# Loading the later weights behind the first B rows, with a new order of work and almost no products of zeros

## The chip, the cores and the metric

The kernel runs on all 8 cores of one Trainium2 chip, four cores to a die. Every core computes 4 of the 32 sequences, with its own copy of all weights, and no core waits for another. The metric is the device time of the slowest core in microseconds (us).

## The reference

The input `x` has 32 sequences of 128 tokens with 128 features. Two residual blocks follow each other:

```
x = x + mamba(moe8(x, cond))          # first half
x = x + moe15(attention(x, bias, mask, null key and value))   # second half
```

- `moe8`: 8 experts of width 64 (gate, up and down products, leaky ReLU), the two best of each token, and one shared pair of experts. The router sees a second input per sequence (`cond`).
- `mamba`: layer norm; a product with `in_proj` that gives `u` and `res`; a causal convolution of 4 taps over `u`; SiLU; products that give `dt`, `B` and `C`; softplus; then the selective scan with 16 states per channel, `h[t] = exp(delta[t]·A)·h[t-1] + delta[t]·B[t]·u[t]`, `y[t] = sum over states of C[t]·h[t]`; the gate by SiLU of `res`; and `out_proj`.
- `attention`: layer norm, 16 query heads of width 64, one shared key and value, a bias of 16x128x128 that is the same for all sequences, a causal mask, a mask of the keys and one null key; `Wo`; layer norm.
- `moe15`: 15 experts of 128x128 and a shared one, three best of each token.

All of it is in float32.

## The kernel before, in words

**Stages and groups.** The program of a core is cut into stages: `set` (constants and preparation), `mix` (moe8), `pre` (all of mamba ahead of the scan), `scan`, `prj` (layer norm and q, k, v), `att`, `ffn` (moe15). The 4 sequences are dealt into groups: all stages but `att` have group 0 (sequence 0), group 1 (sequences 1 and 2) and group 2 (sequence 3); `att` takes the sequences one by one. A stage is cut into items: `scan.t9/1:2` is item t9 of the stage scan for group 1, with its result in PSUM bank 2.

**The order is written out by hand.** The table `ORDER` has one list of items for each engine. Each engine runs its list strictly in that order, and each item first waits for the semaphores of what it reads. So an item whose input is late holds up all that stands behind it in the list. For TensorE (PE) the table also names the banks; the function `take` (called at the start of every PE item) waits until the bank's last user has been read.

**Products of zeros.** A suffix such as `~13` in the PE list puts 13 products of zeros (bf16, 128x256, line 1347, `stay_awake`) ahead of the item, into the item's own bank. They compute nothing; TensorE has one of two clocks, 1.2 and 2.4 GHz, and they are there to fill its idle stretches. The kernel has 101 of them: 12 in the first stage and 89 between the end of the first scan and the end of the last.

**The scan.** For each of the 16 states: `b` on GpSimd (POOL, line 583) multiplies `du` by the state's row of B, which it needs on all 128 partitions; `a` on ScalarE (ACT, line 708) makes the decays in PSUM banks 0 and 1 by turns; `h` on VectorE (DVE, line 942) runs the recurrence in place in one of 6 slots of `chain`; `t` on PE (line 1200) transposes it; `r` on DVE (line 953) adds it, times C, to `acc`. POOL may be 6 states ahead (slots), ACT 2 states (banks).

**How B's rows come.** B comes out of a product as `bc_t` (item `pre.bc`, copied by ACT, line 677). SyncE (SP) stores it to DRAM (`scan.save`, line 502), waits for the store, and loads it back four states at a time, each row to all partitions (`scan.rows0` to `rows3`, line 507). Group 0 has its first four states in another way, from `pre.bw`. `scan.b0/1`, the first of group 1, waits for `scan.rows0/1`.

**The DMA queue.** All transfers are issued by SP. The dictionary `loads` lists the inputs in the order of issue (line 496): heads of x and router weights, `w_gu` in two parts, convolution, `w_down`, `in_t`, `small`, x of sequences 1 to 3 (`x_t`), x again in the other layout (`x_n`), `out_t`, `w_qkv`, null key, `rows`, masks, `bias` (1 MB), `w_o` (0.5 MB), and the expert weights `f_w2` and `f_w1` (1 MB each) with two small ones. None of them waits for anything but the masks. The B rows come behind all of these.

**Bias.** The attention bias is negated by ACT (`set.bias`, line 620, one instruction over 2048 columns) and then masked by POOL (line 562). ACT needs a table for each family of functions: exp and log share one, SiLU is in another; a change of table is an ACT_TABLE_LOAD of its own.

Of the kernel before, what the change touches and what calls it, by code (L numbers as in the profile page):

```python
# [54 lines left out]
scan.t11/0:2 mix.moe/2:3 scan.t12/0:7 scan.t13/0:5 scan.t14/0:2 scan.skip/1:4 scan.t15/0:6~3 scan.gT/0:7~11
mix.xnT/2:5 scan.op/0:2~3 scan.t0/1:6 scan.t1/1:3~2 pre.u/2:7 pre.r/2:5 scan.t2/1:2 scan.t3/1:4 pre.r/1:6
scan.t4/1:3 scan.t5/1:2 scan.t6/1:4 pre.bc/2:3~2 scan.t7/1:6 scan.t8/1:5 scan.t9/1:2 scan.t10/1:7~13 prj.xT/0:4
pre.d/2:6 prj.k/0:3 prj.q0/0:5 scan.skip/2:4 scan.t11/1:2~4 prj.v/0:7 prj.q1/0:4 scan.t12/1:5 scan.t13/1:4~7
scan.t14/1:2~7 prj.q2/0:5 prj.q3/0:3 scan.t15/1:4~2 att.S0/0:6,2 pre.bct/2:5 scan.gT/1:3 att.S1/0:4,7 scan.op/1:3
scan.t0/2:6 scan.t1/2:2~8 scan.t2/2:3~2 prj.xT/1:5~9 prj.v/1:4~6 prj.k/1:7 prj.q0/1:5 scan.t3/2:6 prj.q1/1:4  # L60
scan.t4/2:2 scan.t5/2:7 att.t0/0:5 att.t1/0:3 prj.q2/1:4 prj.q3/1:5 scan.t6/2:6 att.S0/1:2,4 att.t2/0:7 att.t3/0:3
scan.t7/2:5 att.o0/0:6 scan.t8/2:7 scan.t9/2:2 att.o1/0:3 att.S1/1:5,7 att.S0/2:4,2 scan.t10/2:5 scan.t11/2:6
scan.t12/2:3 att.wo/0:7 scan.t13/2:5 att.t0/1:6 scan.t14/2:4~7 scan.t15/2:2~3 att.S1/2:3,0 att.t1/1:1 att.t2/1:7
# [1376 lines left out]
```

## Time and profile before

| what | value |
|---|---|
| three runs | 185.66, 186.75, 183.21 us; median 185.66 |
| profiled execution | 185.2 us; its slowest core (0) has a span of 183.4 us |
| spans of the cores | 177.3 to 183.4 us |
| busy on core 0 | PE 164.1 us (89%), DVE 139.6 (76%), ACT 127.7 (70%), POOL 65.5 (36%) |
| products of zeros | 101, 15.7 us of PE |
| DMA | 10.89 MB |
| chain that ended last | PE 49%, DVE 15%, ACT 14%, issue 10%, DMA 6%, POOL 3% |

The span is from the first to the last instruction of a core; the 1.8 us around it belong to the execution. The times of the chain are shares of the span, followed back from the last instruction. PEclk is the clock that was granted to TensorE: 1.00 is 2.4 GHz, 0.50 is 1.2 GHz. Times below are from the start of the core's span.

### The profile page before, as it was taken

The page shows a single profiled execution, that of the slowest core. Times are in us where ns is not written, and L with a number is a line of the kernel's source. Part 1 is how long each engine was busy: PE and PEld are TensorE (multiplying, and loading weights), DVE is VectorE, ACT ScalarE, POOL GpSimd, SP SyncE. Part 2 cuts the span into 40 slices and gives each one's busy share as a digit, 9 for nine tenths or more (in the row PEclk, how much of TensorE's full clock was granted, in tenths as well). Part 3 has the DMA queues.
Part 4 walks back from the last instruction along what each step waited for, and adds up shares of the span by engine and source line. Part 5 has one row for each costly group of instructions (what it writes and reads, how often), then busy time and mean ns, then how long its engine had stood idle before and what let it go on. Part 6 is the DMA issues. An engine that isn't in the chain of part 4 may idle for free.

```text
span 183.4 us, 4134 instructions; the slowest of 8 cores (177.3 to 183.4 us)
## 1 busy us (share of the span) xinstructions
PE 164.1 (89%) x1175; PEld 134.9 (74%) x1175; DVE 139.6 (76%) x498; ACT 127.7 (70%) x406; POOL 65.5 (36%) x86
## 2 busy tenths in 40 slices
...
GB/s 90 274 250 250 368 170 8 166 5 0 4 81 302 81 0 0 0 121 113 2 0 5 0 0 4 2 2 0 4 0 4 4 0 0 4 0 0 4 44 15
DMA packets 5533, 10.89 MB, mean 59 GB/s; under 512 B 812, under 2 KB 2439, under 8 KB 5128
## 3 DMA queue, kind: packets, MB, share of 16 engines
...
q8 instruction: 10, 0.16, 0.4%
...
## 4 chain that ended last, share of the span: by engine, by line
PE 49%; DVE 15%; ACT 14%; issue 10%; DMA 6%; POOL 3%; DVEq 0%; POOLq 0%; ACTq 0%
PE bank L1065 25%; DVE chain L942 6%; ACT bank L708 5%; DMA rows_w<-b_dram 4%; PE bank L1264 4%; DVE sc L990 4%; PE bank L1254 3%; POOL chain L583 3%; PE bank L1273 3%; DVE acc L953 3%; PE bank L1200 2%; PE bank L1245 2%; ACT sc L750 2%; PE bank L1347 1%; ACT L605 1%
## 5 line engine op out<-in xcount | busy, mean ns | idle before, releaser
L583 POOL TENSOR_TENSOR chain<-du,rows_w 128x256 f32<-128x256 f32 (+1 forms) x48 | 42.3, 911 | 51.3 <-DVE du L934 35.5
L942 DVE TENSOR_TENSOR_SCAN chain<-bank,chain 128x256 f32<-128x256 f32 (+1 forms) x48 | 40.3, 857 | 4.2 <-POOL chain L583 3.2
L708 ACT ACTIVATE bank<-delta,small 128x127 f32<-128x127 f32 (+1 forms) x96 | 34.5, 398 | 12.6 <-DVE chain L942 9.2
L1200 PE MATMUL bank<-ident,chain 128*128 128x128 f32 x128 | 23.5, 309 | 10.2 <-DVE chain L942 4.9
L953 DVE SCALAR_TENSOR_TENSOR acc<-bank,bct,acc 128x256 f32<-128x256 f32 x64 | 28.4, 473 | 1.1 <-PE bank L1200 0.5
L1200 PEld LDWEIGHTS bank<-ident,chain 128*128 128x128 f32 x128 | 16.1, 156 | 17.4 <-DVE chain L942 8.7
L591 POOL TENSOR_TENSOR sc<-sc,den 128x512 f32<-128x512 f32 x16 | 16.7, 1051 | 25.5 <-DVE den L997 25.4
L750 ACT ACTIVATE sc<-sc,neg_max 128x129 f32<-128x129 f32 x64 | 24.9, 400 | 0.0
L796 ACT ACTIVATE fh<-bank,small 128x128 f32<-128x128 f32 (+1 forms) x48 | 17.5, 399 | 9.1 <-PE bank L1065 8.9
L1029 DVE SCALAR_TENSOR_TENSOR x_n<-bank,cw_ffn,x_n 128x128 f32<-128x128 f32 x60 | 18.5, 346 | 6.6 <-PE bank L1065 4.2
L1065 PE MATMUL bank<-xf_t,f_w 128*128 128x128 f32 (+1 forms) x96 | 19.7, 317 | 0.0
L1065 PE MATMUL bank<-f_w,fh 128*128 128x128 f32 x120 | 19.2, 280 | 0.0
L990 DVE CUSTOM_DVE_ANT_0 sc<-bank,bias,vn 128x128 f32<-128x128 f32 x64 | 18.3, 348 | 1.1 <-PE bank L1245 1.1
L1065 PEld LDWEIGHTS bank<-f_w,fh 128*128 128x128 f32 x120 | 16.4, 191 | 1.5 <-issue 0.8
L1347 PE MATMUL bank<-zero_col 128*128 128x256 bf16 x101 | 15.7, 294 | 0.9 <-DVE zero_col L806 0.9
L1065 PEld LDWEIGHTS bank<-xf_t,f_w 128*128 128x128 f32 x96 | 14.1, 191 | 2.2 <-issue 1.6
L1065 PE MATMUL bank<-head,w_gu 128*128 128x128 f32 (+1 forms) x60 | 14.6, 402 | 0.0
L912 DVE TENSOR_TENSOR q_t<-q_t,bank 128x256 f32<-128x256 f32 (+2 forms) x15 | 6.8, 471 | 8.7 <-PE bank L1065 8.6
L1065 PEld LDWEIGHTS bank<-head,w_gu 128*128 128x128 f32 x60 | 11.7, 256 | 1.5 <-issue 0.5
L750 ACT ACTIVATION_READ_ACCUMULATOR sc<-sc,neg_max 128x1 f32 x64 | 12.7, 198 | 0.0
L1347 PEld LDWEIGHTS bank<-zero_col 128*128 128x128 bf16 x101 | 10.5, 105 | 2.4 <-DVE zero_col L806 0.9
L1065 PE MATMUL bank<-x2n_t,w_qkv 128*128 128x128 f32 (+1 forms) x54 | 9.7, 316 | 0.2 <-ACT acc L712 0.2
...
## 6 DMA issues: line engine op xcount, KB each, us to landing
f_w<-in_f_w SPq DMA_DIRECT2D x2, 1024.0 KB, 13.7
rows_w<-b_dram SPq DMA_DIRECT2D x4, 512.0 KB, 10.1
...
bias<-in_bias SPq DMA_DIRECT2D x1, 1024.0 KB, 10.9
...
w_o<-in_w_o SPq DMA_DIRECT2D x1, 512.0 KB, 12.2
...
```

The costliest lines, as they stand in the source:

```text
L583: pool.tensor_tensor(place, du[:, at], rows_w[:, at, s, :].unsqueeze(2).to_broadcast([P, n, DI, P]), ALU.mult).then_inc(*pool_scan.done(it ...
L591: pool.tensor_tensor(p, p, den[:, g % 2, quad].unsqueeze(2).to_broadcast([P, 4, P]), ALU.mult).then_inc(*pool_att.done(item, g))
L708: ins = act.activation(wide[:, :, h, 1:], delta[:, at, h, 1:], ACT.Exp, scale=a_neg[:, h, s:s + 1])
L750: ins = act.activation(sc[:, g % 2, h, :], sc[:, g % 2, h, :], ACT.Exp, bias=neg_max[:, g % 2, h:h + 1], scale=-1.0, accum_out=den[:, g % ...
L796: act.activation(hidden, psum(g, "ffn", f"z{e}")[:, 0:n * P], ACT.Relu, bias=b1).then_inc(*act_ffn.done(item, g))
L942: dve.tensor_tensor_scan(slot(s, g), bank[s % DECAYS][:, 0:n * DI * P], slot(s, g), 0.0, ALU.mult, ALU.add).then_inc(*dve_scan.done(item, g))
L953: dve.scalar_tensor_tensor(out=acc[:, b, :], in0=psum(g, "scan", f"t{s}")[:, i * DI * P:(i + 1) * DI * P], scalar=bct[:, b, s:s + 1], in1= ...
L990: ins = dve.tensor_tensor_reduce(out=sc[:, g % 2, h, 0:P], in0=psum(g, "att", item)[:, (h % 4) * P:(h % 4 + 1) * P], in1=bias[:, h, :], sc ...
L1029: dve.scalar_tensor_tensor(out=x2_n[:, b, :], in0=psum(g, "ffn", f"y{e}")[:, i * P:(i + 1) * P], scalar=cw["ffn"][:, b, e:e + 1], in1=x2_n ...
L1065: return pe.matmul(o, lhsT, rhs, start=True, stop=True)
L1200: ins = pe.transpose(seq(o, j), seq(slot(s, g), j), ident[:])
L1347: pe.matmul(o[:, 0:2 * P], zero_col[:].to_broadcast([P, P]), zero_col[:].to_broadcast([P, 2 * P]), start=True, stop=True)
```

## The change

Four things change; the arithmetic stays as it is.

1. **Loads.** `x_t` moves up behind `gu1`; `null_k` moves behind the masks. Seven loads leave the dictionary `loads` for a new one, `later`, and are issued by items `set.*` of SP's list: `qkv` and `bias` ahead of `scan.save/0`, the other five (2.5 MB: `f_w2`, `eb2`, `w_o`, `f_w1`, `sb2`) between `scan.rows2/1` and `scan.rows3/1`.
2. **Order and banks** of PE, ACT, DVE and POOL are new.
3. **Zeros**: 9 ahead of `mix.lg/0` (7 before), 6 ahead of `mix.mA/0` (5 before), none anywhere else.
4. On ACT `set.aneg` comes early and `set.bias` behind `pre.bc/0`; on POOL `set.bias` moves out of group 1's scan into group 2's.

```diff
@@ ORDER["PE"], two lines of it
-mix.lg/0:2~7 mix.mA/0:3,4~5 mix.wB/0:5 mix.mB/0:6,7 mix.mC/0:2,3 mix.wA/0:6 set.cv0/0:7 set.cv1/0:2 mix.moe/0:3
+mix.lg/0:2~9 mix.mA/0:3,4~6 mix.wB/0:5 mix.mB/0:6,7 mix.lg/1:2 mix.mC/0:3,6 mix.wA/0:7 set.cv0/0:2 set.cv1/0:3
...
@@ ORDER["SP"]
-scan.save/0 scan.rows1/0 scan.rows2/0 scan.rows3/0 scan.save/1 scan.rows0/1 scan.rows1/1 scan.rows2/1 scan.rows3/1
-scan.save/2 scan.rows0/2 scan.rows1/2 scan.rows2/2 scan.rows3/2 ffn.fin/1 ffn.fin/0 ffn.fin/2
+set.qkv/0 set.bias/0 scan.save/0 scan.rows1/0 scan.rows2/0 scan.rows3/0 scan.save/1 scan.rows0/1 scan.rows1/1
+scan.rows2/1 set.f_w2/0 set.eb2/0 set.w_o/0 set.f_w1/0 set.sb2/0 scan.rows3/1 scan.save/2 scan.rows0/2 scan.rows1/2
+scan.rows2/2 scan.rows3/2 ffn.fin/1 ffn.fin/0 ffn.fin/2
...
             "gu0": (w_gu[:, 0:2], gu[:, 0:2]),
             "gu1": (w_gu[:, 2:5], gu[:, 2:5]),
+            "x_t": (head[:, first:], A["head"][:, first:]),
             "conv_w": (conv_row[:], A["conv_w"]),
...
-            "x_t": (head[:, first:], A["head"][:, first:]),
...
-            "qkv": (w_qkv[:, 0:NH * DH + 3 * DH], A["qkv"]),
-            "null_k": (null_k[:], A["null_kv"][0:1, :].to_broadcast([P, DH])),
             "rows": (rows[:], A["rows"].to_broadcast([P, DH + NH + ED])),
             "mask0": (mask_u8[0:1, :], A["mask"]),
             "mask1": (mask_u8[64:65, :], A["mask"]),
+            "null_k": (null_k[:], A["null_kv"][0:1, :].to_broadcast([P, DH])),
+        }
+        later = {
+            "qkv": (w_qkv[:, 0:NH * DH + 3 * DH], A["qkv"]),
             "bias": (bias[:], A["bias"]),
             "w_o": (w_o[:], A["w_o"]),
...
+                def setup(item, g):
+                    sp.dma_start(*later[item]).then_inc(loaded[item], 16)
+
...
-                todo = {"scan": scan, "ffn": ffn}
+                todo = {"set": setup, "scan": scan, "ffn": ffn}
```

The engines' lists at the places that matter, as instructions (in the changed kernel all lines from 500 on are 6 higher: 1065 becomes 1071, 1200 becomes 1206).

PE, first stage, before. Rows on `head` alone are the router's logits (`mix.lg`, 8 columns), `head,w_gu` are gate and up, `ident,cw_mix` spreads the experts' weights, `conv_row,ones` spreads the taps, `w_down,q_t` is the down product `mix.moe/0`.

```order
L1347 MATMUL bank<-zero_col 128x256 x5
L1065 MATMUL bank<-head,w_gu 128x128 x4
L1065 MATMUL bank<-ident,cw_mix 64x128 x4
L1065 MATMUL bank<-head,w_gu 128x128 x6
L1065 MATMUL bank<-ident,cw_mix 64x128 x4
L1065 MATMUL bank<-conv_row,ones 128x512 x2
L1120 MATMUL bank<-w_down,q_t 128x128 x5
L1090 MATMUL bank<-head 128x8
L1091 MATMUL bank<-head 128x8
...
L1065 MATMUL bank<-head,w_gu 128x256 x4
```

And now:

```order
L1353 MATMUL bank<-zero_col 128x256 x6
L1071 MATMUL bank<-head,w_gu 128x128 x4
L1071 MATMUL bank<-ident,cw_mix 64x128 x4
L1071 MATMUL bank<-head,w_gu 128x128 x4
L1096 MATMUL bank<-head 128x8
L1097 MATMUL bank<-head 128x8
...
L1071 MATMUL bank<-head,w_gu 128x128 x2
L1071 MATMUL bank<-ident,cw_mix 64x128 x4
L1071 MATMUL bank<-conv_row,ones 128x512 x2
L1126 MATMUL bank<-w_down,q_t 128x128 x5
```

The logits of group 1 (two of the three pairs that stood behind `mix.moe/0`) now run in the middle of group 0's gate and up products.

ACT, from the SiLU of group 0 to its decays, before (`u_c` is `pre.su`, `bc_t` is `pre.bc`, `small` is `set.aneg`, `delta` is `pre.ab` and `pre.sp`, `rows_w` is `pre.bw`):

```order
15 L668 ACTIVATE u_c<-bank2,small 128x128 x2
16 L651 ACTIVATE q_t<-bank5 128x256
17 L620 ACTIVATE bias<-bias 128x2048
18 L651 ACTIVATE q_t<-bank7 128x2x256
19 L677 ACTIVATE bc_t<-bank2 40x128
20 L605 ACT_TABLE_LOAD
21 L612 ACTIVATE small<-small 128x32
22 L614 ACTIVATE small<-small 128x32
23 L686 ACTIVATE delta<-bank7 128x256
```

And now:

```order
17 L674 ACTIVATE u_c<-bank3,small 128x128 x2
18 L657 ACTIVATE q_t<-bank4 128x2x256
19 L611 ACT_TABLE_LOAD
20 L652 ACTIVATE pr_mix<-lg_mix 128x8
21 L683 ACTIVATE bc_t<-bank6 40x128
22 L626 ACTIVATE bias<-bias 128x2048
23 L692 ACTIVATE delta<-bank2 128x256
```

The bias has moved from ahead of `bc_t` to behind it, one `q_t` and the two `small` have moved up, and the table load and an exp of the router stand ahead of `bc_t`.

PE in the scan of group 1, before. `ident,chain` are transposes of the scan, `u_c,small` is `pre.bc/2`, `ident,y_n` is `prj.xT/0`, `bc_t,dtw` is `pre.d/2`, `x2n_t,w_qkv` are q and k of group 0.

```order
L1200 MATMUL bank<-ident,chain 128x128 x12
L1347 MATMUL bank<-zero_col 128x256 x13
L1200 MATMUL bank<-ident,chain 128x128 x4
L1210 MATMUL bank<-ident,y_n 128x128
L1169 MATMUL bank<-bc_t,dtw 128x128 x2
L1065 MATMUL bank<-x2n_t,w_qkv 128x128 x3
```

And now:

```order
L1206 MATMUL bank<-ident,chain 128x128 x20
L1156 MATMUL bank<-u_c,small 40x128 x2
L1216 MATMUL bank<-ident,y_n 128x128
L1071 MATMUL bank<-x2n_t,w_qkv 128x128 x6
L1206 MATMUL bank<-ident,chain 128x128 x4
L1175 MATMUL bank<-bc_t,dtw 128x128 x2
```

The zeros are gone, and six products of q now stand between the transposes of states 7 and 8. Near the end of group 2's scan, `att.S1/2` and `att.t1/1` have moved from behind the last transpose of the scan (`scan.t15/2`) to ahead of it. On ACT, `pre.r/1` (a SiLU) has moved from beside the SiLUs of group 2 to between the first two decays of group 2, with a table load on either side: 9 table loads in all, 7 before. On DVE, `mix.mC/2`, `scan.r4/0`, `mix.mA/2` and `scan.r5/0` now stand ahead of `scan.h9/0`, and `set.null` stands ahead of the second router.

## Rows read from the trace of the kernel before

**Rows 1.** The cores: span and mean granted clock of PE.

```profile
core 0: 183.4 us, clock 0.944
...
core 3: 177.4 us, clock 0.981
...
core 5: 177.3 us, clock 0.977
...
core 7: 181.3 us, clock 0.952
```

**Rows 2.** Busy time by stretch, core 0; the last three: clock, DMA share, GB/s.

```profile
core 0: us, PE busy (x) PEld busy (x) DVE busy (x) ACT busy (x) POOL busy (x), PEclk, DMA share, GB/s
13.00:23.10 10.10, 10.10 (x34) 8.85 (x34) 2.98 (x17) 2.36 (x8) 0.00 (x0) 0.50 0.91 297
...
60.00:78.00 18.00, 13.70 (x73) 11.56 (x72) 18.00 (x31) 14.48 (x32) 17.51 (x15) 0.72 0.05 14
78.00:100.00 22.00, 19.04 (x165) 15.58 (x164) 20.95 (x65) 14.34 (x53) 8.83 (x12) 1.00 0.16 50
100.00:117.00 17.00, 15.74 (x127) 11.62 (x124) 16.20 (x62) 17.00 (x64) 10.08 (x12) 1.00 0.00 1
...
123.00:181.00 58.00, 57.24 (x445) 48.55 (x445) 37.52 (x184) 42.61 (x149) 8.45 (x9) 1.00 0.02 5
```

**Rows 3.** Products of zeros alone, one stretch, core 0; first column PE busy.

```profile
78.00:100.00 22.00, 6.90 (x52) 4.96 (x51) 0.00 (x0) 1.00 0.16 50
```

**Rows 4.** Busy time of core 3 in the stretch of the start.

```profile
13.00:24.00 11.00, 11.00 (x69) 9.54 (x68) 7.04 (x39) 5.89 (x13) 0.00 (x0) 1.00 0.99 330
```

**Rows 5.** Timeline of SP, core 0: start, length of the issue, what was issued.

```profile
28.93 0.33 SPq L502 DMA_DIRECT2D b_dram<-bc_t  x1
...
49.09 4.28 SPq L507 DMA_DIRECT2D rows_w<-b_dram  x4
```

**Rows 6.** Timeline of SP, core 5.

```profile
23.81 0.32 SPq L502 DMA_DIRECT2D b_dram<-bc_t  x1
28.98 1.29 SPq L507 DMA_DIRECT2D rows_w<-b_dram  x3
```

**Rows 7.** DMA issues of core 0 (count, KB each, median us to landing).

```profile
f_w<-in_f_w SPq DMA_DIRECT2D x2, 1024.0 KB, 13.7
rows_w<-b_dram SPq DMA_DIRECT2D x4, 512.0 KB, 10.1
```

**Rows 8.** Timeline of core 0 around the start of group 1's scan.

```profile
53.52 0.69 DVE L934 TENSOR_TENSOR du<-delta,u_c 128x512 f32<-128x512 f32 x1
...
57.21 12.33 POOL L583 TENSOR_TENSOR chain<-du,rows_w 128x512 f32<-128x512 f32 x10 [8.90 <-DMA rows_w<-b_dram]
58.51 2.44 DVE L942 TENSOR_TENSOR_SCAN chain<-bank,chain 128x512 f32<-128x512 f32 x2 [2.51 <-POOL chain L583]
```

**Rows 9.** Timeline of ACT, core 0, ahead of group 0's scan.

```profile
26.09 0.38 ACT L651 ACTIVATE q_t<-bank 128x256 f32<-128x256 f32 x1
26.35 1.92 ACT L620 ACTIVATE bias<-bias 128x2048 f32<-128x2048 f32 x1
...
28.92 1.28 ACT L605 ACT_TABLE_LOAD   x1
30.21 0.23 ACT L612 ACTIVATE small<-small 128x32 f32<-128x32 f32 x1
...
30.61 0.37 ACT L686 ACTIVATE delta<-bank 128x256 f32<-128x256 f32 x1
```

**Rows 10.** Timeline of PE, core 0: zeros of the start, then group 1's scan.

```profile
3.87 1.25 PE L1347 MATMUL bank<-zero_col 128*128 128x256 bf16 x5
...
75.03 2.82 PE L1200 MATMUL bank<-ident,chain 128*128 128x128 f32 x12
```

**Rows 11.** Timeline of PE, core 0, where the last scan ends.

```profile
122.92 0.39 PE L1242 MATMUL bank<-key_mask,first_row 64*128 64x512 bf16 x2
...
124.14 1.09 PE L1254 MATMUL bank<-ident,sc 128*128 128x128 f32 x8
```

More of the change, by code:

```diff
@@ L55 @@
[L55 to L63, printed above, removed]
-scan.gT/2:5 att.t3/1:4 ffn.xfT/0:2 att.o0/1:6 scan.op/2:1 ffn.lg/0:7 ffn.z0/0:3 ffn.z1/0:5 ffn.z2/0:4 ffn.z3/0:2
```

134 lines of the change are left out of this document (72 added, 62 removed).

## The prediction, made before the changed kernel was timed

> **What bounds the kernel now.** I read the cores first [rows 1]: the metric is the slowest, core 0 with 183.4 us, while cores 3 and 5 run the same program in 177.4 and 177.3 us, so 6 us lie in what differs between cores. Then the busy times by stretch [rows 2]. From 60 to 117 us DVE is busy for 18.00 of 18, 20.95 of 22 and 16.20 of 17 us: the scans bind there, with ACT beside it from 100 us on (17.00 of 17). From 123 us to the end PE is busy for 57.24 of 58 us: the rest of attention and all of moe15 are bound by PE alone. Ahead of 30 us PE is the bound too: in the stretch from 13.0 to 23.1 us it has no idle time, and its clock is 0.50, that is 1.2 GHz. Core 3 did nearly the same stretch at 1.00 and got through 69 products in 11.0 us where core 0 got through 34 in 10.1 [rows 2, 4]. The timeline of SP shows what that costs: core 0 stores the first B at 28.93 us, core 5 at 23.81 [rows 5, 6], 5.1 us earlier.
>
> Two places belong to DMA. On core 5 the store of B waits behind the weights: issued at 23.81, and the loads that need it only at 28.98, 5.2 us later, against 1.4 on core 0, where the weights had landed by then. On core 0 group 1's scan waits for its rows: `du/1` is ready at 54.2 us (53.52 + 0.69), POOL starts at 57.21, released by the rows, and DVE stands idle for 2.51 us [rows 8]. These rows were issued at 49.09 [rows 5]; the first took 8 us.
>
> **The change, part by part.** The sum is made for core 0 of the profiled execution (185.2 us, of which 183.4 span).
>
> *Zeros ahead.* Five zeros fill the time from 3.87 us to the next product at some 4.9 [rows 10]: 0.21 us each. Three more are 0.6 us at most, and nothing if the head or `gu0` lands late. Two stand where the wait for the head hides one: I take **+0.4** (0 to +0.6).
>
> *x_t and the router.* `mix.lg/1` now runs inside group 0's products and needs `x_t`, which moves up behind `gu1`, the transfer that the products ahead of it need themselves; 192 KB at the 297 GB/s of [rows 2] are 0.65 us, and two pairs of products stand between. No stall: **0** (0 to +1). `w_down`, `in_t` and `small` land 0.65 us later and are read later than that.
>
> *Bias on ACT.* Ahead of `delta` (`pre.ab/0`, 30.61 us) on ACT the copy at 26.09 (0.26 to the next start) and both steps of `aneg` (30.21 to 30.61, 0.40) go; an exp of the router comes in, 0.2 to 0.3. The bias (1.92 us) stays ahead of it, the table load (1.28) too [rows 9]. So **−0.3** (−0.6 to 0). B's store gains no more, for its product is ready only just before.
>
> *First B rows ahead of 2.5 MB.* For core 0 nothing, its store waited 1.4 us already. For the warm cores up to 3.8 us of DMA wait, of which only the part counts that POOL does not cover; they don't set the metric: **0** (−1 to 0).
>
> *Group 1's rows.* They need `pre.bc/1`, behind `a11/0`, behind `h9/0`. Four DVE items have moved ahead of `h9/0`, but ACT's two table loads around `pre.su/1` cover them. The queue has nothing in front of these rows in either kernel; `rows0/1` lands as late as before, and whatever DVE gains ahead of 57 us it waits away. **0** (−1 to +3; the upper end is rival 3). `rows3/1` now stands behind 2.5 MB: at 297 GB/s 8.8 us more than the 63 us or so at which the fourth set landed, so 72 us. POOL needs it for its thirteenth product, 57.21 + 12 × 1.23 = 72.0 us [rows 8], and DVE for its own some us later. The cover is POOL's lead of up to six slots; without it the price is what lands beyond 72 us.
>
> *Later weights.* 72 us against a first use beyond 110 us: **0**.
>
> *The cold stretch at the start.* On core 0, 10.1 us at 1.2 GHz cost about 5 us of PE in a stage bound by PE; the difference in B's store, 5.1 us, agrees. In it lay all three router products (8 columns each), and the clock rose once gate and up of group 1 had run. In the changed list two of the three stand ahead of the convolution's products, so less of that kind lies behind them. My estimate is that the clock still falls, but comes back a third sooner: a third of 5 us is **−1.7**. The ends are core 3, which never fell (−5.1), and a fall that also takes what is now ahead (+1.5).
>
> *No zeros later.* From 78 to 100 us PE is busy for 19.04 us, 6.90 of them zeros [rows 2, 3]; the real work is 12.1 of 22 us. From 60 to 78 us it was cold for part of the time on all cores with DVE at 18.00 of 18, so there a cold PE costs nothing. Behind 78 us the zeros probably kept it warm. Without them it should fall at times; a cold stretch of 7 us does 3.5 us less work, and the slack of 9.9 us takes that, save where DVE waits for one product. Such a place is new: six products of q stand ahead of the transposes of state 8. Twelve transposes took 2.82 us cold [rows 10], so four transposes and the q products cost about 2 us more cold than warm. I take **+1.5** (0 to +6).
>
> *Table loads.* Two more on ACT, 2 × 1.28 = 2.6 us, at about 90 us, where DVE holds the lead and ACT has room: **0** (0 to +2.6).
>
> *The tail.* `att.S1/2` takes from 122.92 to 124.14, and one half of the eight transposes behind it, 0.5 us, is `att.t1/1` [rows 11]. Both now run ahead of the last transpose of the scan, where PE has idle time: **−1.7** (−2 to 0).
>
> Sum: 0.4 − 0.3 − 1.7 + 1.5 − 1.7 = −1.8; 185.2 − 1.8 = **183.4 us**. The profiled execution lies 0.5 us below the median of the runs (185.66); I stay with 183.5. A measurement of this kernel tells about 2% from no change, 182.0 to 189.4 us.
>
> **A rule against the change.** The last row of [rows 10] is a run of transposes during which the clock was low, and behind it the clock was 1.00 [rows 2]; the zeros had begun only at its end. The Trainium skill (TensorE: Matmul & The Clock Gate, Part 4: PE-mode transpose) says that transposes don't hold the full clock, as they don't count as busy work. By that rule this trace agrees only in part, since the clock came back upon a stretch made nearly all of transposes.
>
> **Rivals.**
>
> 1. *PE stays cold in the scans* and becomes their bound; this ends slower than before. For it: 52 zeros in 22 us were put where PE's own share is 55% (12.1 of 22). Against it: from 100 to 117 us there are hardly any zeros, and 15.7 of 17 us busy at 1.00 [rows 2]. If PE is cold throughout from 78 to 117 us, its work of 12.1 + 15.0 = 27.1 us takes 54.2 us in a stretch of 39: +15 us. If it is cold for half of that, the lost 10 us of work meet 12 us of slack, but each in-order wait of DVE for q, for the scores and for the transposes is doubled: +6 instead of +1.5, so 188 us, and 190 without the gain at the start. It decides once DVE's idle time between 60 and 120 us passes 4 us. Chance 0.22. The skill's rule on transposes is this rival's full form; I give that full form, 200 us, 0.03 of these.
> 2. *The clock no longer falls at the start* on any core. For it: cores 3 and 5 [rows 1, 4]. Against it: three more zeros at 1 to 5 us lie far ahead of 13 us, and the small products now stand closer to the convolution's. Then 185.2 − 5.1 + 0.1 + 1.5 − 1.7 = 180.0 us. Chance 0.25.
> 3. *The rows of group 1 come later*, because weights of earlier cores stream beside them. For it: eight cores move rows at this time, and the first 512 KB took 8 us although 1 MB of `f_w` behind others took 13.7 [rows 7]. Against it: the cores' weights streamed at 297 GB/s each at the start, all at once. +3 on the forecast: 186.4 us. Chance 0.08.
> 4. *The change doesn't do what it says* (rows still behind the weights): the SP list excludes it but for `rows3/1`, which the fourth term covers.
>
> My forecast has 0.45.
>
> **The numbers.** The forecast's own range is 181.5 to 185.5. The range of 8 in 10 reaches from rival 2's centre less its 1 us of uncertainty, 179, to the upper part of rival 1, 189. Faster by over 2%: rival 2 nearly whole (0.22) and the lowest part of the forecast (0.08), 0.30. Slower by over 2%: the half of rival 1 beyond 189.4 and a little of rival 3, 0.14. Within 2%: 0.56.
>
> **What would show each step.** Start: the granted clock of PE between 12 and 24 us on all cores, and the issue of B's store on the slowest. Bias: `delta` on ACT less than 2.5 us behind `bc_t`. Rows: POOL's first 512-wide product still released by `rows_w`, 8 us behind its issue, the thirteenth not. Zeros: granted clock and DVE idle time from 78 to 117 us. Tail: PE busy without a gap from the last transpose on, some 56 us to the end instead of 58. The prediction is wrong if DVE shows new waits for PE in the scans, or if the slowest core is one whose clock never fell.

## The result and the profile after

The changed kernel takes 190.19 us (median of 4 runs, 189.21 to 191.36) against 184.51 us (183.21 to 186.75); the ratio is 1.0335, 95% interval 1.026 to 1.041. I had predicted 183.5 us: wrong, in size and in sign. The ratios, not the medians, leave out runs in which several cores of a die ran at a lower clock or that were long for their kernel; `i3` below has no other runs and so no ratio, `g2` has only three, and of the profiles of `e1`, `h1` and `i1` only stretches are read in which most cores agree.

The page of the slowest core (core 1): busy line, granted clock in 40 slices, and the group whose idle time grew, from 1.1 us in the profile before (last columns: busy us, mean ns, idle us before it and its releaser).

```profile
PE 162.5 (86%) x1089; PEld 131.8 (70%) x1089; DVE 139.2 (73%) x498; ACT 130.7 (69%) x408; POOL 66.4 (35%) x86
...
PEclk9999999999998597569978579999999999999999
...
L959 DVE SCALAR_TENSOR_TENSOR acc<-bank,bct,acc 128x256 f32<-128x256 f32 x64 | 28.3, 470 | 4.1 <-PE bank L1206 3.1
```

The cores, as in [rows 1]:

```profile
core 1: 189.6 us, clock 0.928
...
core 6: 181.6 us, clock 0.915
```

The mean span of the eight cores has grown, from 179.9 to 184.8 us. To see where, I cut each core's time at four events: SP issues the store of group 0's B; DVE starts group 1's scan (first `h`, 128x512); last `h` of group 1; last `h` of group 2. "Scan 1" is the scan of group 1, "scan 2" that of group 2, "behind it" the time from there to the end. Means over the 8 cores of each profiled execution, in us:

| kernel | B stored | scan 1 starts | scan 1 | scan 2 | behind it | median | ratio to before |
|---|---|---|---|---|---|---|---|
| before | 27.1 | 55.4 | 30.7 | 32.9 | 60.9 | 184.5 | |
| changed | 26.8 | 56.0 | 32.4 | 37.0 | 59.4 | 190.2 | 1.034 |
| e1 old places of zeros | 28.2 | 57.1 | 33.2 | 37.8 | 60.1 | 193.0 | 1.042 |
| e2 before, no late zeros | 28.0 | 56.2 | 30.7 | 34.9 | 60.9 | 187.4 | 1.015 |
| e3 before, new loads | 26.5 | 55.9 | 31.1 | 32.9 | 60.9 | 186.4 | 1.007 |
| e4 changed, 7 table loads | 28.0 | 56.5 | 34.4 | 37.4 | 59.5 | 194.0 | 1.050 |
| f1 changed, router late | 27.9 | 57.1 | 32.2 | 37.1 | 59.4 | 190.2 | 1.037 |
| f2 changed, order pieces back | 27.1 | 56.6 | 32.3 | 37.8 | 59.6 | 191.3 | 1.040 |
| f3 changed, zeros in gaps | 26.7 | 56.0 | 30.9 | 33.9 | 59.6 | 185.4 | 1.010 |
| f4 f1 + f2 + zeros in gaps | 27.2 | 56.0 | 33.4 | 34.7 | 59.6 | 189.2 | 1.027 |
| g3 changed, 36 zeros | 26.1 | 55.9 | 31.7 | 33.9 | 59.6 | 186.9 | 1.018 |
| g4 f3 + start zeros | 26.9 | 56.6 | 30.9 | 33.8 | 59.6 | 186.4 | 1.007 |
| h2 changed, 16 zeros | 25.8 | 55.1 | 31.9 | 35.4 | 59.9 | 186.9 | 1.017 |
| h3 before, r/1 late | 27.8 | 56.6 | 30.3 | 35.4 | 60.9 | 187.7 | 1.019 |
| i1 before, two table loads | 28.8 | 57.6 | 30.7 | 34.3 | 60.9 | 186.7 | 1.007 |
| g1 before, tail 1 | 27.9 | 55.4 | 30.5 | 32.9 | 62.9 | 187.2 | 1.017 |
| h1 before, tail 2 | 27.1 | 55.4 | 30.5 | 32.9 | 64.3 | 188.0 | 1.019 |
| i2 before, tail 3 | 27.1 | 56.6 | 30.8 | 32.9 | 61.0 | 185.3 | 1.005 |
| g2 g1 + start zeros | 26.8 | 55.3 | 30.6 | 32.9 | 62.8 | | 1.007 |

Each row is one execution. Its first two columns vary by chance: seven kernels with the first stage of before start scan 1 at 55.4 to 57.6 us, seven with the new first stage at 55.1 to 57.1. The scans and the rest vary less.

Changed against before: +0.5 up to scan 1, +1.7 in scan 1, +4.1 in scan 2, -1.5 behind it; +5.0 us on the mean span. The scans are the loss. Two cores whose clock did not fall at the start show it. Busy time by stretch (scan 1, scan 2, behind it), columns as in [rows 2]: first core 5 of before, then core 6 of the changed kernel.

```profile
53.10:83.50 30.40, 22.77 (x155) 17.92 (x153) 30.18 (x50) 20.55 (x48) 21.10 (x18) 0.89 0.16 55
83.50:116.40 32.90, 29.03 (x243) 22.38 (x243) 31.80 (x137) 31.02 (x126) 19.37 (x25) 1.00 0.01 2
116.40:177.30 60.90, 57.68 (x447) 48.83 (x447) 38.23 (x186) 43.01 (x151) 8.89 (x9) 0.99 0.02 6
```

```profile
51.10:84.90 33.80, 25.54 (x140) 21.14 (x140) 31.45 (x53) 22.59 (x52) 19.59 (x17) 0.70 0.40 137
84.90:122.20 37.30, 29.16 (x212) 23.27 (x212) 32.84 (x138) 33.10 (x127) 21.84 (x26) 0.86 0.01 2
122.20:181.60 59.40, 56.08 (x425) 47.16 (x425) 37.16 (x183) 42.04 (x148) 8.22 (x8) 1.00 0.02 6
```

In scan 2 PE is busy as long as before (29.16 against 29.03) with 31 products fewer, at a granted clock of 0.86. What it costs is seen where the waits are: six products of k and q of group 1, then transposes of the scan behind them; DVE, on the same core, waits for those. The last two lines are stretches: PE stands still, then works at half the clock.

```profile
96.03 0.84 PE L1260 MATMUL bank<-ident,sc 128*128 128x128 f32 x4 [2.69 <-POOL sc L597]
...
100.41 2.76 PE L1071 MATMUL bank<-x2n_t,w_qkv 128*128 128x256 f32 x6
102.97 0.71 PE L1206 MATMUL bank<-ident,chain 128*128 128x128 f32 x4
...
103.50 0.48 DVE L959 SCALAR_TENSOR_TENSOR acc<-bank,bct,acc 128x256 f32<-128x256 f32 x1 [1.72 <-PE bank L1206]
...
93.40:96.00 2.60, 0.00 (x0) 0.00 (x0) 2.60 (x15) 1.48 (x8) 1.07 (x2) 1.00 0.01 3
96.80:103.20 6.40, 5.48 (x21) 4.74 (x21) 4.85 (x15) 5.34 (x22) 2.96 (x4) 0.50 0.00 0
```

First PE idles 2.69 us behind POOL; then the clock is low, the six products take 2.76 us (1.46 at full clock, in `e1` below), and DVE stands for 1.72 us. It is the second low stretch of this scan: the first came on this core at 89 to 93 us, behind 2.11 us of idle PE.

### The profile page after: what moved, and what is told of

It reads as the page before. It is cut to its first block, busy times and chain, and to the rows that moved or that the text cites. A ratio compares the mean times of both kernels' runs of the same rounds, so it can differ in the third digit from the quotient of the medians.

```text
span 189.6 us, 3948 instructions; the slowest of 8 cores (181.6 to 189.6 us)
## 1 busy us (share of the span) xinstructions
PE 162.5 (86%) x1089; PEld 131.8 (70%) x1089; DVE 139.2 (73%) x498; ACT 130.7 (69%) x408; POOL 66.4 (35%) x86
## 4 chain that ended last, share of the span: by engine, by line
PE 52%; DVE 19%; ACT 11%; issue 8%; DMA 7%; POOL 1%; DVEq 0%; SPq 0%; POOLq 0%; ACTq 0%
PE bank L1071 30%; DVE chain L948 8%; DVE acc L959 5%; DMA rows_w<-b_dram 4%; ACT sc L756 4%; PE bank L1279 3%; PE bank L1251 3%; PE bank L1126 3%; DMA w_gu<-in_gu 2%; PE bank L1260 2%; PE bank L1270 2%; PE bank L1206 2%; DVE sc L996 2%; ACT bank L714 1%; DVE y_n L859 1%
## 5 line engine op out<-in xcount | busy, mean ns | idle before, releaser
L714 ACT ACTIVATE bank<-delta,small 128x127 f32<-128x127 f32 (+1 forms) x96 | 34.3, 397 | 10.8 <-DVE chain L948 10.7
L1071 PE MATMUL bank<-xf_t,f_w 128*128 128x128 f32 (+1 forms) x96 | 17.6, 316 | 0.0
L1071 PE MATMUL bank<-f_w,fh 128*128 128x128 f32 x120 | 17.5, 280 | 0.0
L1071 PEld LDWEIGHTS bank<-f_w,fh 128*128 128x128 f32 x120 | 15.4, 191 | 0.5
L1071 PE MATMUL bank<-head,w_gu 128*128 128x128 f32 (+1 forms) x60 | 14.8, 404 | 0.5 <-DMA w_gu<-in_gu 0.5
L1071 PE MATMUL bank<-x2n_t,w_qkv 128*128 128x128 f32 (+1 forms) x54 | 12.1, 373 | 1.7 <-DVE acc L959 1.0
L1260 PE MATMUL bank<-ident,sc 128*128 128x128 f32 x64 | 10.3, 296 | 2.7 <-POOL sc L597 2.7
L1071 PEld LDWEIGHTS bank<-x2n_t,w_qkv 128*128 128x128 f32 x54 | 9.9, 238 | 2.8 <-issue 2.1
## 6 DMA issues: line engine op xcount, KB each, us to landing
w_o<-in_w_o SPq DMA_DIRECT2D x1, 512.0 KB, 10.6
```

What stands on the lines that cost most here:

```text
L714: ins = act.activation(wide[:, :, h, 1:], delta[:, at, h, 1:], ACT.Exp, scale=a_neg[:, h, s:s + 1])
L1071: return pe.matmul(o, lhsT, rhs, start=True, stop=True)
L1260: ins = pe.transpose(seq(o, j), sc[:, g % 2, 4 * i + j, 0:P], ident[:])
```

## The experiments

Of each edit the lines below show only the pieces of a list that differ; the rest of the line is left out.

**Theory 1:** without zeros PE's clock falls in its gaps inside the scans, and DVE's in-order waits for PE grow. **Theory 2:** the new order and the two extra table loads cost, whatever the clock. **Theory 3:** the later weights collide with group 1's rows. **Theory 4:** the router products in the middle of the first rise of the clock.

### e1 to e4: one part each

`e1`, the 89 late zeros back at their old items (for instance):

```diff
-scan.op/1:7 att.t0/0:5 prj.xT/1:3 scan.t1/2:7 scan.t2/2:2
+scan.op/1:7 att.t0/0:5 prj.xT/1:3~9 scan.t1/2:7~8 scan.t2/2:2~2
```

> The changed kernel with the 89 late products of zeros put back at the same items of PE's list as before. Theory 1 (the clock falls in the scans without them, and the in-order waits of DVE for PE grow): group 2's scan falls from 37.0 us back to about 33, no core falls below 1.00 behind 85 us, and the median comes to 184 to 186.5 us, a ratio of 0.99 to 1.01 to the kernel before. Theory 2 (the new order of the lists costs the time whatever the clock is, by products of q ahead of transposes and two more table loads): the zeros only add work, group 2's scan stays above 36 us, median 189 to 192 us.

Ratio 1.042 (1.028 to 1.055), scan 2 at 36.6 to 38.4 us. By the numbers theory 2; the trace says something else. Core 6: scan 2 has a clock of 0.91, and the timeline shows why.

```profile
88.60:126.70 38.10, 31.27 (x260) 25.13 (x257) 33.36 (x139) 33.01 (x127) 21.89 (x26) 0.91 0.01 2
...
98.89 1.11 PE L1260 MATMUL bank<-ident,sc 128*128 128x128 f32 x4 [2.79 <-POOL sc L597]
99.79 2.13 PE L1353 MATMUL bank<-zero_col 128*128 128x256 bf16 x9
101.71 0.64 PE L1216 MATMUL bank<-ident,y_n 128*128 128x128 f32 x2
102.14 1.91 PE L1353 MATMUL bank<-zero_col 128*128 128x256 bf16 x8
...
105.61 1.46 PE L1071 MATMUL bank<-x2n_t,w_qkv 128*128 128x256 f32 x6
```

In the new order the gap is ahead of `att.t0/0`, and the old places are behind it. So the clock fell all the same, and 17 zeros ran at the low clock ahead of work that DVE needs: 4 us of them in the way. The edit did not do what theory 1 needed; `f3` does.

`e2`, the kernel before with its 89 late zeros out:

```diff
-scan.t0/2:6 scan.t1/2:2~8 scan.t2/2:3~2 prj.xT/1:5~9 prj.v/1:4~6
+scan.t0/2:6 scan.t1/2:2 scan.t2/2:3 prj.xT/1:5 prj.v/1:4
```

> The kernel before without its 89 late products of zeros, nothing else. Theory 1: cold stretches appear between 78 and 117 us, group 2's scan goes from 32.9 to 36 us or more, median 188 to 191 us (ratio 1.02 to 1.035). Theory 2: the old order gives PE's products early enough for DVE to need no full clock, ratio 0.99 to 1.01.

Ratio 1.015 (1.007 to 1.024), between both. Scan 2 grows by 2.0 us, and its clock is 0.90 where it was 1.00 (core 5):

```profile
89.80:124.80 35.00, 27.52 (x208) 21.12 (x208) 31.79 (x136) 31.43 (x126) 19.47 (x25) 0.90 0.01 2
```

So in the old order the zeros are worth 2.0 us, not the 5.9 that the two scans lost.

`e3`, the kernel before with only the DMA part, that is `x_t` early, `later`, and SP's list as changed:

```diff
-scan.save/0 scan.rows1/0
+set.qkv/0 set.bias/0 scan.save/0 scan.rows1/0
...
+scan.rows2/1 set.f_w2/0 set.eb2/0 set.w_o/0 set.f_w1/0 set.sb2/0 scan.rows3/1
```

> The kernel before in PE's, ACT's, DVE's and POOL's lists, with only the DMA part of the change: x_t behind gu1, and the weights of attention and experts issued behind the first rows of B. Theories 1 and 2 both say that this part costs nothing: ratio 0.985 to 1.005, with the rows of core 5's kind issued 1.4 us behind the store in place of 5.2. Theory 3 (the later weights collide with group 1's rows): group 1's scan starts 2 us or more later, ratio 1.01 to 1.02.

Ratio 1.0065 (1.001 to 1.012), scan 2 as before, scan 1 0.4 us longer. Theory 3 is out as the cause of the loss in the scans; the part brings nothing either.

`e4`, the changed kernel with 7 table loads:

```diff
@@ PE
-scan.t7/1:5 pre.bc/2:3 prj.xT/0:7
+scan.t7/1:5 pre.r/1:7 pre.bc/2:3 prj.xT/0:7
...
-prj.v/0:3 pre.r/1:2 scan.t12/1:5
+prj.v/0:3 scan.t12/1:5
@@ ACT
-pre.su/2 pre.r/2 prj.norm/0
+pre.su/2 pre.r/2 pre.r/1 prj.norm/0
...
-scan.a0/2 pre.r/1 att.nc/0
+scan.a0/2 att.nc/0
```

> The changed kernel with pre.r/1 moved up behind pre.r/2 on PE and ACT, so that ACT has 7 table loads again and not 9. Theory 1: nothing at all waits for these 2.6 us, median 189 to 190.5 us. Theory 2b (the table loads are on the path, for ACT is busy for 33 of 37 us there): median 187 to 188 us, group 2's scan about 2 us shorter.

Ratio 1.050 (1.036 to 1.064): both theories miss. On core 1 `pre.r/1` now stands ahead of `prj.norm/0`, and DVE waits for that in scan 1:

```profile
DVE y_n L859 <- ACT rstd_prj L642: 1.9, 1, 1.9
```

Scan 1 is 2.0 us longer. Scan 2 is no shorter for two loads less (37.4), so they seem hidden there by a PE at the low clock; that is argued, for the edit moved a product too. It tells nothing of their price otherwise; `i1` does.

### f1 to f4: start, order, clock

`f1`, the router of group 1 back behind moe8's sum (and its step on DVE behind `mix.mv/0`):

```diff
-mix.mB/0:6,7 mix.lg/1:2 mix.mC/0:3,6
+mix.mB/0:6,7 mix.mC/0:3,6
...
-mix.lg/2:6 mix.mA/1:4,7
+mix.lg/2:6 mix.lg/1:7 mix.mA/1:4,7
```

> The changed kernel with the router products of group 1 (mix.lg/1, 8 columns each) back behind the sum of moe8, and its softmax on DVE behind mix.mv/0. Theory 4 (these products stand in the middle of PE's first rise of the clock; where it has not risen by then it does not rise until 25 us, as on core 1 of the changed kernel and cores 3 and 5 of the run with zeros, which store B at 32.1 to 32.7 us): no core stores B later than 30.5 us, and the median falls by 1 to 2.5 us to 187.5 to 189.5. Rival (the late rise has nothing to do with them): a core at 32 us in this profile too or the same median, 190 us. Group 2's scan stays 37 us by both.

1.037 (1.030 to 1.044): the median didn't move, so theory 4 doesn't explain the loss. What it was made for is real on core 1 of the changed kernel: the taps' products take 3.78 us there and 1.98 on core 6, and PE gets through 49 products where core 6 gets through 106, in the same 14.8 us.

```profile
14.90 3.78 PE L1071 MATMUL bank<-conv_row,ones 1*128 1x512 f32 x4
...
10.70:25.50 14.80, 14.80 (x49) 10.73 (x48) 7.08 (x19) 1.34 (x6) 2.50 (x3) 1.00 0.43 129
```

(The second row's clock, 1.00, is what the profile has; see the end.) It stored B at 32.1 us. Such a start came on 3 of 64 profiled cores with the router products ahead and on none of 96 without: too few to call the router its cause.

`f2`, two pieces of the order back:

```diff
-pre.bc/2:3 prj.xT/0:7 prj.q0/0:2 prj.q1/0:4 prj.q2/0:6 scan.t8/1:3
+pre.bc/2:3 scan.t8/1:3 prj.xT/0:7 prj.q0/0:2 prj.q1/0:4 prj.q2/0:6
-scan.op/1:7 att.t0/0:5 prj.xT/1:3 scan.t1/2:7 scan.t2/2:2 scan.t3/2:6
+scan.op/1:7 prj.xT/1:3 scan.t1/2:7 scan.t2/2:2 scan.t3/2:6 att.t0/0:5
```

> The changed kernel with two pieces of PE's list back as before: the transposes of state 8 of group 1 ahead of the projection of group 0, and att.t0/0 (which waits for POOL) behind the transposes of states 1 to 3 of group 2 instead of ahead of them. No zeros. Theory 2 (in-order waits behind q and behind POOL are the second half of the loss; the kernel before lost only 2.0 of the 4.1 us when its zeros were taken): group 2's scan 34.5 to 35.5 us in place of 37.0, group 1's 31 to 31.8 in place of 32.4, median 187 to 188.5. Theory 1 (it is the clock alone): group 2's scan 36.5 to 37 us, median 189.5 to 191.

1.040 (1.030 to 1.049), scan 1 at 32.3, scan 2 at 37.8: what theory 2 forecast did not come. But the edit does not settle the order. Each piece brought a wait of its own: the transposes of state 8 take bank 3, which `pre.bc/2` holds until ACT has copied it, so PE stands for 2.67 us on seven cores and 3.57 on one; and ahead of the projection of group 1 it then stands 4.45 us for DVE.

```profile
74.20 1.09 PE L1206 MATMUL bank<-ident,chain 128*128 128x128 f32 x4 [2.67 <-ACT bc_t L683]
```

`f3`, 72 zeros where the changed kernel's own trace has PE idle:

```diff
+scan.gT/0:7~12
...
+scan.t5/1:4~9 scan.t6/1:6 scan.t7/1:5~3 pre.bc/2:3 prj.xT/0:7~12
...
+pre.bct/2:3~3 scan.gT/1:7~12
...
+scan.op/1:7 att.t0/0:5~16 prj.xT/1:3~5
```

> The changed kernel with 72 late zeros that stand where its own trace has PE idle (ahead of the items that wait for DVE or POOL: the gates of groups 0 and 1, states 5 and 7 of group 1, the two projections, att.t0/0), not where the kernel before had them. Theory 1: the clock is 1.00 from 84 us on, group 2's scan 33 to 34.5 us, median 186 to 187. Theory 2: the clock is 1.00 and the scan of group 2 still 35 to 36 us, median 188 to 189. If the scan stays at 37 or more, neither the clock nor idle PE is what costs there.

1.010 (0.997 to 1.023), 185.4 us. Core 7, both scans and the rest, and what DVE still waits for in scan 2:

```profile
52.00:82.00 30.00, 22.55 (x164) 18.46 (x164) 30.00 (x53) 22.33 (x53) 19.49 (x17) 0.94 0.49 159
82.00:115.80 33.80, 29.49 (x249) 22.89 (x248) 32.68 (x139) 32.67 (x127) 21.91 (x26) 1.00 0.01 2
115.80:175.40 59.60, 56.19 (x425) 47.31 (x425) 37.16 (x184) 42.26 (x148) 8.21 (x8) 1.00 0.02 6
...
DVE sc L996 <- PE bank L1251: 0.2, 1, 0.2
DVE chain L948 <- ACT bank L714: 0.2, 1, 0.2
```

In scan 2 the clock is 1.00 on this core, and of DVE's waits for PE 0.2 to 0.3 us are left on every core. In scan 1 core 7 has none, cores 0 to 3 still have 0.7 to 1.2 us. On the mean, scan 1 is 1.5 us shorter and scan 2 3.2: **4.7 of the 5.9 us lost in the scans are the clock.** Theory 1 is shown, by a run that adds only work that computes nothing.

`f4`, `f1`, `f2` and zeros in the gaps at once, those of `att.t0/0` and of the projection as one run:

```diff
+scan.op/1:7 prj.xT/1:3~12 scan.t1/2:7 scan.t2/2:2 scan.t3/2:6 att.t0/0:5
```

> The changed kernel with the three edits at once: router of group 1 late, the two pieces of order back, 68 zeros in the gaps. Theories 1, 2 and 4 together: group 2's scan 33 us, group 1's 31, no core with B later than 30.5 us; what is left of the change is the DMA part and the tail (-1.5 us), so 182.5 to 184.5 us, ratio 0.985 to 1.0. If they are not additive, 185 to 188.

1.027 (1.015 to 1.039): not additive. (It has 63 zeros in the gaps, not 68.) Core 1 shows why scan 1 takes 33.4 us and not 30.9: PE waits for bank 3 as in `f2`, the clock falls, and only then come the 12 zeros of the projection, in 2.77 us. ACT stands 4.04 us for that projection, and DVE for ACT's next decay.

```profile
72.16 1.09 PE L1206 MATMUL bank<-ident,chain 128*128 128x128 f32 x4 [3.58 <-ACT bc_t L683]
73.04 2.77 PE L1353 MATMUL bank<-zero_col 128*128 128x256 bf16 x12
...
76.06 0.37 ACT L730 ACTIVATE x2n_t<-bank,small 128x128 f32<-128x128 f32 x1 [4.04 <-PE bank L1216]
...
DVE chain L948 <- ACT bank L714: 3.2, 1, 3.2
```

On core 5, where PE had waited only 1.23 us, the same 12 zeros took 1.50 us and DVE's wait was 0.8. So it is the mistake of `e1` once more, zeros behind the gap.

### g1 to g4: the tail, the start, which zeros

`g1`, the kernel before with the tail's part:

```diff
-att.t0/1:6 scan.t14/2:4~7 scan.t15/2:2~3 att.S1/2:3,0 att.t1/1:1 att.t2/1:7
+att.t0/1:6 att.S1/2:1,0 scan.t14/2:4 att.t1/1:3 scan.t15/2:2~3 att.t2/1:7
```

> The kernel before with only the tail's part of the change: the scores of att.S1/2 ahead of the transposes of state 14 of group 2 (in the place of 7 zeros), att.t1/1 ahead of those of state 15; everything else, the other 82 late zeros too, as before. The stretch from the last step of the scan to the end was 59.4 us in the changed kernel on every core against 60.9; by my term of the tail it is 59.2 to 59.7 here, the scan of group 2 stays at 32.9 to 33.3, and the median falls by 1.0 to 1.6 us: 182.5 to 183, ratio 0.991 to 0.995. Rival (PE's order ahead of the end delays the scan by as much): scan 34 us or more, ratio 1.0.

1.017 (1.011 to 1.023). A mistake of mine: banks 1 and 0 hold the scan's decays. PE stood for them (core 0), and with it the transposes behind:

```profile
PE bank L1242 <- DVE chain L942: 2.5, 1, 2.5
```

`g2`, `g1` with 12 more zeros:

```diff
+set.cv1/0:2~4 mix.moe/0:3~4
+mix.lg/2:5 mix.lg/1:4~4
```

> g1 and 12 more zeros in the first stage, four each ahead of the second convolution row, of the sum of moe8 and of the router of group 1, where the clock falls at 12 to 15 us on most cores. If zeros can hold the clock there: B stored at 24.5 to 26 us on every core (before 23.8 to 29.8, mean 27.1), the spans of the cores within 2 us of one another, median 179 to 181, ratio 0.97 to 0.985. Rival (the fall has another cause, for instance what was ahead of it, and the zeros only add 1.3 us warm or 2.6 us cold to a PE that has no idle time there): mean of B's store 28 to 29 us, ratio 1.0 to 1.01.

1.007 (1.002 to 1.012) against `g1`'s 1.017, measured together. Here the zeros did hold the clock: between 12 and 24 us it is 1.00 on six of the eight cores (0.86 on cores 0 and 7), where it fell on every core of `g1` (0.57 to 0.86). The gain expected of that did not come: B is stored 1.1 us earlier on the mean, between 24.5 and 29.0 us, and the scan of group 1 starts no earlier (55.3 us, 55.4 in `g1`). Part of the reason is on ACT: on three cores at full clock (1, 2 and 4) the bias, which stands ahead of the copy of B, has not landed yet. The first row is the clock of core 1 from 12 to 24 us, the second its ACT.

```profile
12.00:24.00 12.00, 12.00 (x77) 10.34 (x77) 6.59 (x39) 4.67 (x12) 0.00 (x0) 1.00 0.55 171
...
24.28 1.91 ACT L620 ACTIVATE bias<-bias 128x2048 f32<-128x2048 f32 x1 [1.41 <-DMA bias<-in_bias]
```

`g3`, of `f3`'s zeros only the 36 from `pre.bct/2` on:

> The changed kernel with only the 36 zeros of the gaps around the scan of group 2 (gates of group 1, att.t0/0, projection of group 1). Theory 1: group 2's scan 33.8 to 34.5 us, group 1's still 32.4, tail 59.5; median 186.5 to 187.5, ratio 1.012 to 1.02. Rival (the clock in group 2 is set by what happened in group 1): group 2's scan stays above 35.5.

As theory 1 said: scan 2 33.9, 1.018 (1.011 to 1.025).

`g4`, `f3` with start zeros as in `g2` (the last four ahead of `mix.mA/1`):

> The changed kernel with the 72 zeros in the gaps and 12 in the first stage, four each ahead of the second convolution row, of the sum of moe8 and of gate and up of group 1. If zeros hold the clock at the start: B stored at 25 to 26 us on every core (27.1, 26.8, 26.7 on the mean so far), median 182 to 184. Rival as for g2: mean store 28 us, median 186 to 187.

1.007 (1.001 to 1.013), B stored at 26.9 us on the mean, no earlier than in `f3`. In this order the clock at the start fell on seven of eight cores in spite of the zeros.

### h1 to h3, i1 to i3: what was open

`h1`, the tail with other banks:

```diff
+att.t0/1:6 att.S1/2:3,7 scan.t14/2:4 att.t1/1:6 scan.t15/2:2~3 att.t2/1:0
```

> The kernel before with only the tail's part of the change, this time with the scores of att.S1/2 in banks 3 and 7. (In g1 they stood in banks 1 and 0, which hold the decays of the scan until its last states: PE waited 2.46 us for DVE's chain, and the tail grew to 62.6 us.) If the tail's gain of the change is the place of att.S1/2 and att.t1/1: tail 59.2 to 60 us against 60.9, scan of group 2 32.9 to 33.3, ratio 0.990 to 0.996. Rival (the 1.5 us come from elsewhere in the new lists): tail 60.5 to 61, ratio 0.998 to 1.002.

1.019 (1.008 to 1.031). Bank 7 is freed by ACT, which comes to it only behind the last decays (core 4):

```profile
PE bank L1242 <- ACT a_n L769: 2.4, 1, 2.4
PE bank L1254 <- ACT p_t L758: 0.8, 1, 0.8
```

`i2`, the same with the banks that DVE has freed by then (behind them, `att.t3/1`, `ffn.xfT/0`, `ffn.z0/0` and `ffn.z3/0` get banks 0, 3, 2, 3):

```diff
+att.t0/1:6 att.S1/2:2,4 scan.t14/2:3 scan.t15/2:5~3 att.t1/1:1 att.t2/1:7
```

> The kernel before with att.S1/2 ahead of state 14 in the two banks that DVE has freed there (2 and 4; in g1 and h1 the banks were held by the scan's decays or by ACT, and the tail grew to 62.6 and 63.7 us). att.t1/1 stays where it was, so 1.2 of the 1.7 us can be gained. By my term: tail 59.6 to 60.1 us, group 2's scan 32.9 to 33.2, ratio 0.992 to 0.997. Rival (every earlier place of the scores costs in this order): tail over 61, ratio over 1.0.

1.005 (1.000 to 1.010), tail 60.94. PE's work behind the scan fell by 0.5 us (core 4: 57.16 us, 434 products, against 57.68 and 447), and the tail is as long as before. A bank is held here too, for less: state 15 now takes bank 5, so its three zeros wait 0.32 us for DVE, and its transposes, the scan's last, run 0.9 us behind the scan's end at 118.2 us; in the kernel before they run at once (116.42, end 116.40).

```profile
118.20:179.10 60.90, 57.16 (x434) 48.11 (x432) 38.31 (x187) 43.08 (x151) 8.97 (x9) 1.00 0.02 6
...
118.76 0.49 PE L1347 MATMUL bank<-zero_col 128*128 128x256 bf16 x3 [0.32 <-DVE acc L953]
119.09 0.38 PE L1200 MATMUL bank<-ident,chain 128*128 128x128 f32 x2
```

`h2`, the changed kernel with 16 zeros ahead of `att.t0/0` alone:

> The changed kernel with 16 zeros at one place alone, ahead of att.t0/0, where PE has been idle for 2.7 us behind POOL. If this one gap is what makes the clock fall in the stretch that hurts (six products of q and the transposes of group 2 at 1.2 GHz): group 2's scan 34 to 35 us in place of 37.0, median 187 to 188, group 1's scan 32.4 as before. If the clock needs the other gaps filled too: group 2's scan 36 to 37, median 189.5 to 190.5.

1.017 (1.007 to 1.028), scan 2 35.4, between the two theories' numbers: this one gap is 1.7 of the 3.2 us, the others the rest.

`h3`, the kernel before with `pre.r/1` late:

```diff
@@ PE
+scan.t14/1:2~7 pre.r/1:6 prj.q2/0:5
@@ ACT
-scan.a9/1 pre.r/1 pre.r/2
+scan.a9/1 pre.r/2
...
+scan.a0/2 pre.r/1 prj.q2/0
```

> The kernel before with pre.r/1 taken out of the run of three Silu steps and put behind scan.a0/2 on ACT, as in the changed kernel, so that ACT has 9 table loads and not 7 (2.6 us more), zeros and all else as before. By my term: nothing waits for it, group 2's scan stays at 32.9 and the ratio within 0.996 to 1.004. Rival (ACT, busy for 33 of 37 us there, is on the path): group 2's scan 34 to 35.5 us, ratio 1.006 to 1.014.

1.019 (1.008 to 1.031), scan 2 34.8 to 36.5, at full clock on seven of eight cores; but PE's product for it moved too. `i1` adds the loads alone, by a Silu of one column:

```diff
+                    if (s, g) == (1, 2):
+                        table["exp"] = False
+                        act.activation(idle_col[:], eps_col[:], ACT.Silu)
                     exp_and_ln()
```

> The kernel before with a single Silu of one column on ACT between scan.a0/2 and scan.a1/2, which brings two table loads (2.6 us) with it; nothing is moved. In h3 the loads came with a product of pre.r/1 that stood ahead of others on PE, and group 2's scan grew by 1.9 to 3.6 us. If the loads themselves are the cost: group 2's scan 34.5 to 35.5 us, ratio 1.008 to 1.015. If it was PE's order: 32.9 to 33.4 us, ratio 0.997 to 1.004, and my term of 0 for the loads stands.

1.007 (1.001 to 1.013); scan 2 34.2 or 34.3 on every core, +1.4 us. Core 3, ACT:

```profile
84.28 0.64 ACT L732 ACTIVATE q_t<-bank 128x256 f32<-128x256 f32 x2
84.93 1.28 ACT L701 ACT_TABLE_LOAD   x1
86.22 0.20 ACT L701 ACTIVATE idle_col<-eps_col 128x1 f32<-128x1 f32 x1
86.43 1.28 ACT L606 ACT_TABLE_LOAD   x1
```

Of 2.76 us on ACT a half reaches the path. The Trainium skill (ScalarE: Activation LUTs, What ACT_TABLE_LOAD costs) has about 1283 ns for the load and about 1380 ns more for a drain. The trace agrees on the load, and shows no drain here: the next step starts 1.29 us after the load began.

`i3`, `i2` with `g2`'s start zeros, settles nothing (193.8 to 195.9 us in its runs):

> i2 with the 12 zeros of g2 in the first stage. g2 stood 1% below g1 in the same call, though the mean of B's store was only 1.1 us earlier. If that holds: ratio to the kernel before 0.008 to 0.012 below that of i2, 0.98 to 0.988. If it was chance: as i2, or 0.3% above it.

No version was shown to be faster than the kernel before.

## Why the prediction was wrong

Up to scan 1 my terms were 0.4 - 0.3 - 1.7 = -1.6 us, and +0.5 was measured on the mean span; for the two scans +1.5, and +5.9; for the tail -1.7, and -1.5. So 4.4 of the 6.8 us between forecast and result lie in the scans.

- **No zeros later, +1.5: the step that failed; 4.7 us.** I set PE's lost work (3.5 us) against its idle time of the stretch (9.9 us) and let only one place count. But PE's idle time lies in gaps behind POOL and DVE, and its work comes in blocks behind them, at the low clock that the gap has left; slack elsewhere does not pay for that, as DVE waits in order. That the clock would fall I had; the waits that it lengthens I counted at one place, and took the gaps for a reserve. In the old order the same step costs 2.0 us (`e2`), near my value: I priced the removal on the old order's trace for a kernel with a new order. The 4.7 lie inside the 0 to +6 that I gave the term.
- **Rival 1 was what happened.** I gave it 0.22, and 188 us, or 190 without the gain at the start, which is what was measured. Its threshold, 4 us of idle DVE between 60 and 120 us, is passed: 6.7 us on core 0, against 2.0 before. Core 0 of the changed kernel, waits of DVE in that stretch:

```profile
DVE acc L959 <- PE bank L1206: 4.0, 3, 1.9
DVE x_n L969 <- PE bank L1200: 1.3, 1, 1.3
DVE sc L996 <- PE bank L1251: 0.4, 1, 0.4
```

  Its full form, 200 us, did not come. The Trainium skill (TensorE: Matmul & The Clock Gate, Part 4: PE-mode transpose) says that the full clock doesn't engage for transposes. These runs don't show it either way: scan 2 of `f3` ran at 1.00, but only 64 of its 249 products on core 7 are transposes.
- **Table loads, 0: wrong, +1.4 when PE is at full clock** (`i1`), near what `f3` still has over before in scan 2 (1.0). In the changed kernel they seem to hide behind the cold PE (`e4`; argued). 4.7 from `f3` and 1.4 from `i1` make 6.1 of the 5.9 us, but they come from different kernels and need not add up; that the rest of `f3` is the loads is not shown.
- **Zeros ahead, +0.4: 0.** The first product of gate and up starts at 5.37 us on the mean, 5.34 before.
- **Cold stretch at the start, -1.7: wrong.** 7 of 8 cores fell (core 1 by the rate of its products, see the end), 6 before, and B's store moved by -0.25 us on the mean. Over seven kernels with either first stage it is 27.7 us with the old and 27.0 with the new, and scan 1 starts at 56.2 us with both. Nor is a held clock worth the 5.1 us that two cores of one profile had suggested, in rival 2 above all: `g2` held it on six cores, and scan 1 began no earlier than in `g1`. Why a core's clock falls there stays open.
- **Rows of group 1, 0; rival 3, +3:** from the store of group 1's B to its scan 9.5 us before, 10.4 now, +0.9. Over the same seven and seven kernels it is 9.7 and 10.5 us, and 10.6 in `e3`, which has the new loads alone; so some 0.7 us of it seem real, though the kernels with the old loads reach from 8.8 to 10.8. It is as much as B's store gains above. `rows3/1` behind the 2.5 MB was late: POOL waited 1.1 to 3.6 us for it at its thirteenth product on five of the eight cores, which it did on none before. In scan 1 DVE never waited for POOL, so the price was 0, by the cover that I had named. **x_t, 0:** right, no stall. **Later weights, 0:** one of them has an early use that I overlooked. `set.null`, moved ahead of the second router on DVE, reads `w_qkv`, and DVE stood for it 0.9 to 2.1 us on four cores. These four store B at 23.9 to 25.9 us, earlier than the other four, so no price of it is shown. Core 2, then core 0:

```profile
73.50 2.49 POOL L589 TENSOR_TENSOR chain<-du,rows_w 128x512 f32<-128x512 f32 x2 [3.60 <-DMA rows_w<-b_dram]
...
18.31 1.23 DVE L821 TENSOR_TENSOR sc<-w_qkv,null_k 128x1024 f32<-128x1024 f32 x1 [1.74 <-DMA w_qkv<-in_qkv]
```

- **Bias, -0.3: 0.** From B's store to `delta` it is 1.68 us before ([rows 5], [rows 9]) and 1.67 now (25.40 to 27.07 on core 0): the bias stands where load and `aneg` stood.
- **Tail, -1.7: -1.5 measured, but not for my reason alone.** PE has 22 products fewer behind the scan (425 for 447, 56.08 us for 57.68), and the stretch is 0.8 to 1.5 us shorter in every kernel with the new lists. The move of the scores alone gave nothing in three runs, but in each of them a bank was held, so they don't refute my reason. Whether the place of the scores or the rest of the new lists brings the gain, stays open; so does which piece of the new order makes it lose 4.7 us and not 2.0 without zeros.
